# Stage products of an attention tower cut into pieces, with other steps for the stages and another order at the end

**Trace summary.** The page is one execution under the profiler, slowest core; times in us unless marked ns, Lnnn a source line. Parts: engine busy times, 40 slices in busy tenths (PEclk is TensorE's granted clock), DMA queues, the critical chain, the costliest instruction groups (busy, mean ns, idle before and its releaser), DMA issues.

```text
span 483.7 us, 7496 instructions
## 1 busy us (share of the span) xinstructions
PE 429.8 (89%) x2703; PEld 229.5 (47%) x2703; DVE 328.1 (68%) x705; ACT 250.2 (52%) x440; POOL 85.9 (18%) x89
## 2 busy tenths in 40 slices
PE   9779989998998978998998978998999887995797
PEld 3443233235767453335656443334656423584464
DVE  6778877777574897278566898188688842636562
ACT  6347775685653447675663536664453576410232
POOL 4651045034310021023310021011000020100120
PEclk9999997999998989999999989999999999998699
DMA  6706031060000400052000400042000000000011
GB/s 210 201 18 268 3 90 43 0 172 6 1 1 3 131 1 1 0 153 67 2 1 3 130 2 0 1 121 56 1 1 3 1 1 1 0 1 2 0 44 45
DMA packets 18524, 21.61 MB, mean 45 GB/s; under 512 B 2860, under 2 KB 17336, under 8 KB 18232
## 3 DMA queue, kind: packets, MB, share of 16 engines
q1 hardware_dynamic: 18488, 21.13, 14.8%
HBM read 6.31 MB, written 2.10 MB: 17 GB/s over the span
## 4 chain that ended last, share of the span: by engine, by line
PE 55%; DVE 24%; issue 10%; ACT 5%; DMA 2%; POOL 2%; SPq 2%; DVEq 0%; POOLq 0%; ACTq 0%
PE ps L453 26%; PE mx_ps L453 10%; DVE negmax L1162 9%; PE pv_ps L453 8%; PE st_ps L453 8%; DVE bst L905 2%; PE ps L489 1%; DMA h<-xt 1%; DVE qkf L1025 1%; SPq L396 1%; DVE hn L1008 1%; DVE h L960 1%; ACT probs L859 1%; ACT L830 1%; DVE mv L909 1%
## 5 line engine op out<-in xcount | busy, mean ns | idle before, releaser
L859 ACT ACTIVATE probs<-st_ps 128x512 f32<-128x512 f32 x256 | 146.0, 598 | 111.0 <-PE st_ps L453 109.5
L1162 DVE TENSOR_REDUCE negmax<-mx_ps 128x1 f32<-128x512 f32 x256 | 165.0, 682 | 49.5 <-PE mx_ps L453 48.9
L453 PE MATMUL mx_ps<-kr,qr 96*128 96x512 bf16 x256 | 99.2, 391 | 17.1 <-DVE negmax L1162 14.3
L453 PE MATMUL st_ps<-qr,kr 98*128 98x512 bf16 x256 | 97.9, 386 | 2.7 <-ACT probs L859 1.9
L453 PE MATMUL pv_ps<-probs,vaug 128*32 128x512 f32 x512 | 69.1, 612 | 0.0
L453 PEld LDWEIGHTS mx_ps<-kr,qr 96*128 96x128 bf16 x256 | 24.7, 98 | 92.9 <-DVE negmax L1162 67.8
L453 PEld LDWEIGHTS st_ps<-qr,kr 98*128 98x128 bf16 x256 | 24.9, 99 | 19.0 <-ACT probs L859 11.3
L1255 POOL TENSOR_TENSOR grs<-gvar,mhalf 128x2 f32<-128x2 f32 x4 | 2.8, 691 | 133.8 <-DVE gvar L1062 133.8
L1224 POOL TENSOR_TENSOR vaug<-vstage,fpack 128x512 f32<-128x512 f32 x8 | 10.2, 1280 | 85.6 <-PE pv_ps L453 85.6
L453 PEld LDWEIGHTS pv_ps<-probs,vaug 128*32 128x32 f32 x512 | 10.1, 108 | 26.0 <-issue 23.0
L453 PE MATMUL ps<-hid 32*128 32x128 f32 (+1 forms) x228 | 18.4, 281 | 4.2 <-DVE qkf L1025 4.2
(11 more groups left out here) (301 smaller groups left out, 757.3 us busy)
## 6 DMA issues: line engine op xcount, KB each, us to landing
qr<-split SPq DMA_DIRECT2D x48, 128.0 KB, 2.4
kr<-split SPq DMA_DIRECT2D x48, 128.0 KB, 2.4
hid<-weights SPq DMA_DIRECT2D x1, 1920.0 KB, 10.9
hn<-xt SPq DMA_DIRECT2D x3, 512.0 KB, 3.5
out_dram<-hn SPq DMA_DIRECT2D x6, 256.0 KB
rpack<-rest SPq DMA_DIRECT2D x1, 1223.0 KB, 5.5
hid<-front_weights SPq DMA_DIRECT2D x3, 256.0 KB, 4.5
h<-xt SPq DMA_DIRECT2D x1, 512.0 KB, 5.5
```

Source lines behind the costliest of these rows:

```text
L453: return nc.tensor.matmul(o, a, b, start=start, stop=stop, skip_group_check=check)
L859: nc.scalar.activation(probs[:, kt % 2, j, :], st_ps[:, step % 2, :], ACT.Exp).then_inc(exp_done, 1)
L1162: nc.vector.tensor_reduce(negmax[:, n % 2, m % GS:m % GS + 1], mx_ps[:, m % 2, :], AX, ALU.max, negate=True).then_inc(max_done, 1)
```

**Timings so far.**

| | before |
|---|---|
| median of 3 runs | 488.98 us (488.03 to 492.52) |
| profiled execution | 485.62 us, span 483.7 us |
| TensorE busy (PE) | 429.8 us, 89% |
| VectorE busy (DVE) | 328.1 us, 68% |
| ScalarE busy (ACT) | 250.2 us, 52% |
| GpSimd busy (POOL) | 85.9 us, 18% |
| mean granted TensorE clock | 0.972 |

**Task.**

```python
qkv = einsum('bysd,ed->byse', x, w_qkv) + b_qkv        # 16 heads, q k v of 16
attn = softmax(einsum('bhqd,bhkd->bhqk', q, k) / sqrt(16))
h = einsum('bse,oe->bso', attn @ v, w_out) + b_out
h = concatenate([cls_tok, h], axis=1)
# retention, on layernorm(h): S = g*S + k_t v_t^T; y_t = S q_t; per-head group norm over tokens
h = h + groupnorm(y) @ Wo.T
# feed-forward, on layernorm(h), rank 64, 1024 hidden
h = h + gelu(layernorm(h) @ U1 @ V1 + b1) @ U2 @ V2 + b2
```

**Modification.**

`stages` can give a stage several steps: its entry in `AT` is then a tuple, and TensorE does an equal share of the stage's products at each of them (`Piece`). The other engines, which go by `walk`, do their part at the last of these steps. `walk_behind` puts the named stages of one engine a step later still (not in the last pass). Many steps in `AT` are others: FV0 and FV1 go from step 28 to steps 34 to 38 and 42 to 43, with the copy of their result from step 40 to 45 and the replication of queries and keys from 32 to 34. The order in `END` is another, with some stages in pieces.

```diff
-    "FQ0": 7, "FK0": 11, "FQ1": 14, "FK1": 14, "FV0": 28, "FV1": 28, "VT": 5, "OP0": 8, "OP1": 8, "HT": 12,
-    "RQ0": 14, "RQ1": 14, "RK0": 16, "RK1": 18, "RV0": 17, "RV1": 19, "KT0": 20, "KT1": 22, "KV0": 24, "KV1": 24,
-    "A00": 26, "A01": 26, "A02": 27, "A03": 27, "Y0": 28, "A10": 29, "A11": 29, "A12": 31, "A13": 31, "Y1": 33, "GM": 35, "GV": 37, "WO0": 40, "WO1": 40,
-    "HU": 45, "U1": 48, "H0": 53, "H1": 53, "H2": 53, "Q0": 53, "Q1": 53, "H3": 53, "H4": 53, "Q2": 53, "Q3": 53,
-    "H5": 53, "H6": 53, "Q4": 53, "Q5": 53, "H7": 53, "Q6": 54, "Q7": 54, "V0": 56, "V1": 60, "SQ0": 10, "SK0": 12,
-    "SQ1": 17, "SK1": 19, "LA": 11, "SS": 25, "GZ": 38, "LB": 43, "XS": 4,
+    "FQ0": (8, 8, 11), "FK0": (10, 11, 11), "FK1": (19, 19), "FV0": (34, 36, 37, 38), "VT": 5, "FV1": (42, 43),
+    "FQ1": (14, 15, 16), "OP0": (7, 8), "OP1": 9, "HT": 12, "RK0": 20, "RQ0": (14, 15), "RQ1": (16, 16, 17),
+    "RV0": (20, 21), "RK1": (18, 18), "RV1": (20, 22, 22), "KT0": 20, "KT1": 22, "KV0": 24, "KV1": 24, "A00": 25,
+    "A02": 26, "A03": 26, "Y0": 28, "A11": 29, "A01": 25, "A10": 28, "A12": 30, "A13": 30, "GM": 35, "Y1": 32,
+    "WO0": (39, 40, 40, 40), "WO1": 40, "U1": (47, 49, 49), "GV": 36, "HU": 45, "H0": 51, "H1": 51, "H2": 51,
+    "Q0": 51, "Q1": 51, "H3": 51, "H4": 51, "Q2": 51, "Q3": 51, "H5": 51, "H6": 51, "Q4": 51, "Q5": 51, "V0": 55,
+    "H7": 51, "Q6": 52, "Q7": 52, "SK0": 15, "V1": 56, "SQ0": 14, "SQ1": 17, "SK1": 23, "LB": 43, "GZ": 38,
+    "LA": 10, "SS": 25, "XS": 4,
 }
...
 AT_FIRST = {
-    "FQ0": -20, "FK0": -15, "FQ1": -10, "FK1": -6, "FV0": -4, "FV1": -2, "SQ0": -15, "SK0": -10, "SQ1": -6, "SK1": -3,
+    "FQ0": (-19, -18), "FK0": -16, "FQ1": (-14, -13, -11), "FK1": (-8, -8), "FV0": (-6, -5, -4, -3),
+    "FV1": (-2, -2), "SQ0": -15, "SK0": -13, "SQ1": -6, "SK1": -4,
 }
 END_FIRST = 4
 END = [
-    (B - 2, "HU0 HU1 U1"), (B * NG - 1, "NR"), (B - 2, "H0 H1"), (B - 1, "VT0 VT1"), (B - 2, "Q0"),
-    (B - 1, "OP0 OP1"), (B - 2, "H2 H3"), (B - 1, "LA"), (B - 2, "H4 Q1 Q2 Q3"), (B - 1, "HT0 HT1"), (B - 2, "H5"),
-    (B - 1, "RQ0 RK0 RV0 RQ1 RK1 RV1 KT0 KT1 KV0 KV1 SS A00 A01 A02 A03 Y0"),
-    (B - 1, "A10 A11 A12 A13 Y1 GM GV"), (B - 2, "H6 Q4 Q5 Q6"),
-    (B - 1, "GZ WO0 WO1 LB"), (B - 2, "H7 Q7"), (0, "CW CS"), (B - 1, "HU0 HU1"), (B - 2, "V0"), (0, "CN"),
-    (B - 1, "U1"), (B - 2, "V1"), (0, "CT"), (B - 1, "H0 H1 H2"), (0, "CU"), (B - 1, "H3 H4"), (0, "CH"),
-    (B - 1, "H5 H6 H7 Q0 Q1 Q2 Q3 Q4 Q5 Q6 Q7"), (0, "CQ"), (B - 1, "V0 V1"), (0, "CV"),
+    (B - 2, "HU0 HU1 U1"), (B * NG - 1, "NR"), (B - 2, "H0"), (B - 1, "VT0 VT1"), (B - 2, "H1 H2"),
+    (B - 1, "OP0 OP1"), (B - 2, "H3"), (B - 1, "LA"), (B - 2, "Q0 Q1 Q2 Q3 H4 H5"),
+    (B - 1, "HT0/0/2 HT0/1/2 HT1 RQ0/0/2 RK1/0/2 RK0/0/2 RV0/0/3 RQ0/1/2 RK0/1/2 RK1/1/2 RV0/1/3 RV0/2/3 KT0 KT1 RV1 A00 A01 KV0 KV1 SS A02 A03 RQ1 Y0 A10 A11"),
+    (B - 2, "H6"), (B - 1, "A12 A13"), (B - 2, "H7"), (B - 1, "Y1 GM GV"), (B - 2, "Q4 Q5"), (B - 1, "GZ"),
+    (B - 2, "Q6"), (B - 1, "WO0 WO1 LB"), (B - 2, "Q7"), (0, "CW"), (B - 2, "V0/0/2"), (0, "CS"), (B - 1, "HU0 HU1"),
+    (B - 2, "V0/1/2"), (0, "CN"), (B - 1, "U1"), (B - 2, "V1"), (0, "CT"), (B - 1, "H0 H1 H2"), (0, "CU"),
+    (B - 1, "H3 H4"), (0, "CH"), (B - 1, "H5 H6 H7 Q0 Q1 Q2 Q3 Q4 Q5 Q6 Q7"), (0, "CQ"), (B - 1, "V0/0/2 V0/1/2 V1"),
+    (0, "CV"),
 ]
 DELAYED = ("HU", "U1", "H0", "H1", "H2", "H3", "H4", "H5", "H6", "H7", "Q0", "Q1", "Q2", "Q3", "Q4", "Q5", "Q6", "Q7", "V0", "V1")
 
+VECTOR_BEHIND = ("FK0", "H1", "KT1", "KV1", "Q5", "SK0")
+SCALAR_BEHIND = ("A03", "A10", "FQ1", "OP0", "Q6", "SK0", "U1", "WO0")
+
 PAIRS = ("VT", "HT", "HU")
 
-CLS_START = {"C0": 29, "C1": 34, "C2": 39, "C3": 41, "C4": 43}
+CLS_START = {"C0": 29, "C1": 33, "C2": 39, "C3": 41, "C4": 42}
 NR_LAG = 4
 MT_EARLY = 6
 
 
 
-REP = [32, 0]
-V_COPY, V_COPY_FIRST = [40, 1], [-40, -39]
+REP = [34, 2]
+V_COPY = [45, 0]
+V_COPY_FIRST = [-40, -39]
 REST_LOAD, CLASS_NORM = 5, 25
-W_SPLIT = [-62, -62, -57, 30, 33, 34, 37, 38, 39, 40]
-X_LOAD = 61
+W_SPLIT = [-62, -62, -57, 30, 31, 34, 37, 39, 40, 40]
+X_LOAD = 63
 WARM, WARM_AGAIN = 9, 8
 
 
...
+Piece = namedtuple("Piece", "at of")
+WHOLE = Piece(0, 1)
+
+
+def stages(it, in_pieces=False):
...
+    def place(t, name, b, at, now):
+        steps = at if isinstance(at, tuple) else (at,)
+        pieces = [Piece(i, len(steps)) for i in range(len(steps))] if in_pieces else [WHOLE]
+        for step, piece in zip(steps if in_pieces else steps[-1:], pieces):
+            if step == now:
+                out.extend([(t, f"{name}{ft}", b, piece) for ft in range(KC)] if name in PAIRS else [(t, name, b, piece)])
+
...
-        walk = [(it, t, STEPS * it + t, [(n, b) for u, n, b in stages(it) if u == t])
-                for it in range(-1, B + 1) for t in range(STEPS)]
+        def walk_of(in_pieces):
+            out = []
+            for it in range(-1, B + 1):
+                placed = stages(it, in_pieces)
+                for t in range(STEPS):
+                    out.append((it, t, STEPS * it + t, [entry[1:] for entry in placed if entry[0] == t]))
+            return out
+
+        walk = [(it, t, step, [(name, b) for name, b, _ in todo]) for it, t, step, todo in walk_of(False)]
+
+        def walk_behind(names):
+
+            out, held = [], []
+            for it, t, step, todo in walk:
+                behind = [] if it == B else [entry for entry in todo if entry[0] in names]
+                out.append((it, t, step, held + [entry for entry in todo if entry not in behind]))
+                held = behind
+            return out
+
+        walk_pieces = walk_of(True)
         block = ctx.enter_context(nc.Block())
 
...
+            def tokens_out(key, lhs, weights, i, mine, low_ready=None):
+                n = KC * (3 if isinstance(lhs, list) else 1)
                 for a in range(2):
                     last = product(bank(key)[:, a * D:(a + 1) * D], lhs, weights,
-                                   slice((2 * i + a) * P, (2 * i + a + 1) * P), slice(0, D), low_ready)
+                                   slice((2 * i + a) * P, (2 * i + a + 1) * P), slice(0, D), mine, low_ready, before=n * a, of=2)
-                inc_full(last, key)
+                if mine(2 * n - 1, 2 * n):
+                    inc_full(last, key)
...
+                begin = piece.at == 0
+
+                def mine(i, of):
+                    return piece.at * of <= i * piece.of < (piece.at + 1) * of
...
-            for it, t, step, todo in walk:
+            for it, t, step, todo in walk_pieces:
...
-                for name, b in todo:
-                    stage(name, b)
+                for name, b, piece in todo:
+                    stage(name, b, piece)
...
-            for it, t, step, todo in walk:
+            for it, t, step, todo in walk_behind(SCALAR_BEHIND):
...
-            for it, t, step, todo in walk:
+            for it, t, step, todo in walk_behind(VECTOR_BEHIND):
```

More of the change, by code:

```diff
@@ L116 @@
+X_LOAD = 63
 WARM, WARM_AGAIN = 9, 8
-def stages(it):
+Piece = namedtuple("Piece", "at of")
+WHOLE = Piece(0, 1)
+def stages(it, in_pieces=False):
     if it == B:
         order = [(name, b) for b, names in END for name in names.split()]
-        return [(1 if i < 3 else END_FIRST, name, b) for i, (name, b) in enumerate(order)]
-    out = []
+        out = []
+        for i, (entry, b) in enumerate(order):
+            name, at, of = entry.split("/") if "/" in entry else (entry, 0, 1)
+            piece = Piece(int(at), int(of))
+            if in_pieces or piece.at == piece.of - 1:
+                out.append((1 if i < 3 else END_FIRST, name, b, piece))
+        return out
+    out = []
+    def place(t, name, b, at, now):
[4 more added lines that the diff above has]
+                out.extend([(t, f"{name}{ft}", b, piece) for ft in range(KC)] if name in PAIRS else [(t, name, b, piece)])
@@ L127, in stages @@
         if it == 0:
-            out += [(t, name, 0) for name, at in CLS_START.items() if at == t]
+            for name, at in CLS_START.items():
+                place(t, name, 0, at, t)
         if step >= GS + NR_LAG and (step - NR_LAG) % GS == 0 and (step - NR_LAG) // GS - 1 < B * NG:
-            out.append((t, "NR", (step - NR_LAG) // GS - 1))
+            out.append((t, "NR", (step - NR_LAG) // GS - 1, WHOLE))
         for name in AT:
             front = name in FRONT_STAGES
-            if front and step == AT_FIRST.get(name):
-                out.append((t, name, 1))
+            if name in AT_FIRST:
+                place(t, name, 1, AT_FIRST[name], step)
             b = 1 if it < 0 and name == "XS" else it + 1 if front else it - 1
@@ L137, in stages @@
                 continue
-            if (AT_OPEN if it < 0 else AT).get(name) == t:
-                out += [(t, f"{name}{ft}", b) for ft in range(KC)] if name in PAIRS else [(t, name, b)]
+            if it >= 0 or name in AT_OPEN:
+                place(t, name, b, (AT_OPEN if it < 0 else AT)[name], t)
```

(122 more changed lines are left out.)

30 lines of the change are left out of this document (15 added, 15 removed).

**Estimate beforehand.** The prediction took TensorE, at 89% of the span, to bound the kernel. Its terms, 4 + 3 - 1 + 2 + 4 + 1, gave 13 us less, of which it kept 11: 478 us, range 467 to 490.

**Outcome.** Faster: a run takes 3.2% less time than it did.

| | before | after |
|---|---|---|
| median (4 runs each) | 488.5 us | 472.12 us (470.07 to 472.28) |
| ratio after to before, 95% interval | | 0.968 [0.964, 0.972] |
| profiled execution, span | 485.62 us, 483.7 us | 472.1 us, 470.3 us |
| TensorE busy | 429.8 us | 429.1 us |
| TensorE idle (span less busy) | 53.9 us | 41.2 us |

The kernel before spreads from 483.6 to 496.7 us over all sessions, along with its mean granted clock (0.979 to 0.952); executions more than 1.5% above its fastest are left out of every ratio, so a ratio can stand nearer to 1 than two medians.

What follows compares the result with a forecast made beforehand.

Steps and rivals of the forecast that it cites:

- Time comes only from TensorE's waits and its low clock: Whole kernel: TensorE, at 89% of the span, sets the time, so savings come only from its waits and low granted clock.
- The wait for the group norm: Before WO0: value projections laid over the steps ahead save 4 of 5.7 us; WO0's earlier first piece gives 1 us back.
- The masked products: Masked-product stretch: products start a step earlier but lose the value projections as filler; 2 us saved.
- Slow clock: Behind the waits for norm and masked products, in three batches: about 9 us lost to slower products, 3 us of it saved.
- The waits for the maxima: TensorE's 31 short waits for row maxima, 14.3 us in all: about 4 us saved.
- Shorter bursts: Between the row maxima: shorter bursts of products should save about 4 of the 14.3 us of waits.
- Results taken a step later: Of the delayed results only KV1 on VectorE, FQ1 and SK0 have work on their engine; counted as zero.
- The last pass: Last part, 6 of 20 us idle at clock 0.74: chain through Y0 and Y1 changes little; 1 us saved.
- The strongest way to a slower kernel: Steps 24 to 33: VectorE outlasts TensorE, wait grows some 3 us per batch, 498 us; slower by over 1% given 0.14.

**Why the prediction was right, and where its terms were off.**

The main cause of the measured 16.4 us (488.5 to 472.12 us, ratio 0.968 [0.964, 0.972]) is that TensorE, whose work is the same 429 us, waits less: its idle time falls from 53.9 to 41.2 us, 12.7 of the 13.4 us between the two profiled spans. (The profiled execution of the kernel before, 485.62 us, is 2.9 us shorter than its median; later executions of 488 to 489 us were granted 0.965 to 0.968 of the clock, the profiled one 0.972, but no trace shows where those 2.9 us lie.) By place, the idle time falls by 2.9 us ahead of the loop, 3.3 and 3.4 us in passes 1 and 2, 1.4 us in pass 3 and 2.4 us behind the loop, and rises by 0.6 us in pass 0.

Four parts do it together:

- Products are cut into pieces that lie where TensorE would wait. With every stage whole again the kernel took 482.54 us and idled 54.3 us; passes 1 and 2 were 3.8 and 3.9 us longer.
- The value projections lie where the group norm is awaited. Put back whole they cost 4.7 us (476.78 us).
- The ends: with the start's steps and the last pass's order as before the kernel took 478.2 us.
- The first masked products come a step earlier, so that VectorE masks them ahead of the state updates. This holds the gain more than it adds to it: TensorE's idle time in steps 16 to 31 of pass 2 is 1.2 us against 1.4 before, though the value projections have left that stretch. But with that one step put back the kernel took 482.85 us, 10.7 us more, and mostly not by waiting: idle time rose by 3.3 us, while the same products took 437.2 us for 429.1, at a mean clock of 0.957 for 0.982.

The parts lean on each other. Undone one by one they cost 32 us in sum, twice the gain; some of that is counted twice, since the kernel with every stage whole also undoes the pieces of the value projections and of the start. Made alone in the kernel before, neither the projections' new place (ratio 0.997 [0.992, 1.002]) nor the earlier masked products (0.998 [0.993, 1.003]) gives a clear gain.

Point by point:

- *Time comes only from TensorE's waits and its low clock.* Right. The busy time of no engine changed by more than 0.7 us; only TensorE's weight loads, which overlap its products, took 2.7 us less.
- *The wait for the group norm: 4 us less by the value projections in front of it, 1 us back by WO0's earlier first piece.* Too large for this wait, which fell from 5.7 to 4.6 us in three passes. The term was priced for three passes, but pass 3 has no value projections and keeps its 1.9 us; in the other two the wait fell from 1.9 to 1.35. The new place paid at the maxima as well: in steps 32 to 47 of pass 2 all idle time fell from 3.6 to 1.7 us, and with the projections back at step 28 the waits for the maxima in that pass rose from 0.7 to 2.4 us, more than the 0.5 us of the norm.
- *The masked products: 2 us less.* Near in size, but its step of reasoning was incomplete. The wait of 1.39 us in each of three passes became 0.72 us for the state's input and 0.45 for a row maximum in two of them and 0.47 in the third, 1.4 us less in all. Only the lost filler and one step were weighed, not that the earlier step puts the first two masks ahead of the state updates on VectorE, on which 10.7 us depend.
- *Slow clock: 3 us less.* Seen where it was forecast, but not in the sum. In steps 32 to 47 of pass 2 the granted clock rose from 0.93 to 1.00. TensorE's busy time fell by 2.6 us in passes 1 and 2 together; pass 3, whose clock fell from 1.00 to 0.98 behind its unchanged 1.9 us wait for the norm, took 1.4 us more, and over the span 0.7 us are left.
- *The waits for the maxima: 4 of 14.3 us less.* Right in kind, too small: 7.6 us are left. In passes 1 and 2 they fell from 2.9 and 3.2 us to 0.7 each, but in pass 3 they rose from 2.1 to 2.7. "Shorter bursts" is only part of it: a wait of 1.38 us behind twelve pairs of OP products is gone in pass 2, but in pass 3 the same pairs, cut in the same way, leave 1.46 us (1.39 before): pass 3 has no projections of a next image to lie in the gap.
- *Results taken a step later: nothing.* Right: with both lists empty the kernel took 471.8 us.
- *The last pass: 1 us less.* Too small. The stretch behind the last step of the loop went from 79.9 to 77.3 us.
- *The start.* Left out of the sum, and 2.4 us: the waits for maxima between the first row-maximum product and the loop fell from 4.1 to 1.7 us.
- *The strongest way to a slower kernel: VectorE outlasts TensorE in steps 24 to 33.* It did not happen: the two waits left there are 0.72 and 0.45 us. The danger was real, though: with the masked products back at their old step a wait of 2.4 us stood there in passes 1 and 2.

So the direction and the range (467 to 490 us, 472.12 measured) rest on the right bound, and that 478 us came this near is in part luck, since the terms below it held errors that cancel: by the two traces 1.1 us for the 3 of the norm and 0.7 for the 3 of the clock, but 6.7 for the 4 of the maxima and 2.6 for the 1 of the last pass. What stays open is how the 10.4 us lost without pieces divide among the stages: the value projections' own pieces are worth only 1.5 us by the medians (whole at steps 38 and 43: 473.61 us).

**What to carry to other kernels.**

Where several engines walk one list in the same order, read each wait of the bound engine together with the other engine's order just before it: a product one step earlier can put its reader ahead of unrelated work. Lay independent products, in pieces where that helps, on a wait that can't be shortened, and count in which passes there are such products at all: cutting a long run of products took no wait away in the pass that had nothing to lay in the gap. Price parts of a schedule change together, since one wait taken away alone can come back as another.

**What the runs showed of the hardware.**

A wait of TensorE costs more than its length when the clock falls behind it. With the four masked products put back, 35.1 us of pass 2 were granted 0.90 of the clock, by estimate some 7.0 us at the lower level of 1.2 GHz (35.1 x 0.10 x 2), behind a wait of 2.37 us, and the same products took 32.73 us for 30.23: 2.5 us more, twice the 1.2 us that the idle time itself grew by. The Trainium skill, "TensorE: Matmul & The Clock Gate", section Terms, puts the penalty near the throttled time times one minus the granted share; by that, an estimate, 7.0 us at half the clock would cost 3.5. The trace has 2.5, so here the rule gives too much.

Not every wait of this length is followed by a fall. In the kernel with the value projections back at step 28 the wait for the norm was 1.9 us and passes 1 and 2 were granted the full clock, while in the kernel before, behind the same 1.9 us in pass 1, a pair of products took 0.63 us for 0.40. In pass 3 the same 1.9 us was followed by a clock of 1.00 in steps 32 to 47 before and of 0.92 after. Which waits let the clock fall was not settled.
